# Local attention layers: each window step in four overlapped parts, q and k as halves of four heads, roots on VectorE

## The diff under test

The columns of wq and wk are put in another order on the host, so that a partition holds one half (32 features) of a head and four heads share a tile; the two halves of the same head are then in two tiles on the same partitions, and the rotation is elementwise work (`rotated`). The sums of squares are made compact: GpSimd adds the squares of the two halves, and PE multiplies them, as weights, with four columns of `blk32`, which gives 16 numbers for each token. VectorE takes the inverse root by 12 chained instructions on 128x16 elements. That of q is the scale of the exponential; that of k goes back through two transposes (`spread`) and is multiplied on. Scores are made of 16 products of 32 rows for all 8 heads at once, in four banks, where they were 8 of 64 rows in two goes. The step is put into another order on every engine: q of the window after next and k are projected around the scores, and output and sum of a window come one step later. The memsets at the start of the stage are gone.

```diff
-                pool.memset(kt[:, :, :, :], 0.0).then_inc(s_ini, 1)
-                pool.memset(v[:, :, :], 0.0).then_inc(s_ini, 1)
-                pool.wait_ge(s_ini, 2)
+                def squares_of(i, x):
+                    pool.wait_ge(s_sq, upto(i, 2, x + 1))
+                    pool.wait_ge(s_ss, i)
+                    pool.tensor_tensor(sqs[:, x, :], sq[:, x, A], sq[:, x, Bh], ALU.add).then_inc(s_sp, 1)
+                def turned_by(i, x):
+                    pool.wait_ge(s_x1, upto(i, 2, x + 1))
+                    pool.wait_ge(s_ad, max(0, upto(i - 1, 2, x + 1)))
+                    t_ = tab[:, 2 * x:2 * x + 1, WIN + off(i):2 * WIN + off(i)].to_broadcast([P, HM, WIN])
+                    pool.tensor_tensor(halves(ta[:, x]), halves(xe[:, x]), t_, ALU.mult).then_inc(s_a, 1)
+                    pool.wait_ge(s_a, upto(i, 2, x + 1))
+                    pool.wait_ge(s_rt, upto(i, 2, x + 1))
+                    if x == 0:
+                        pool.wait_ge(s_sc, 2 * att(i))
+                    out = tb[:, 1, :] if x else qt[:, :, :].rearrange("p m n -> p (m n)")
+                    pool.tensor_tensor(out, tb[:, x, :], ta[:, x, :], ALU.add).then_inc(s_ad, 1)
...
+                def body(i, attend, more, more2):
+                    if more:
+                        squares_of(i + 1, 1)
+                        turned_by(i + 1, 1)
+                    if more2:
+                        shifted(i + 2)
+                        squares_of(i + 2, 0)
+                        turned_by(i + 2, 0)
...
-                def squares(i, x):
-                    pe.wait_ge(s_sq, upto(i, 2, x + 1))
-                    pe.wait_ge(s_n, upto(i, 2, x))
-                    pe.matmul(p_ss[:, :], g["blk64"][:, :], sq[:, x, :], start=True, stop=True).then_inc(s_ss, 1)
-
-                def turn(i, x):
-                    pe.wait_ge(s_x1, upto(i, 2, x + 1))
-                    pe.wait_ge(s_rt, upto(i, 2, x))
...
+                def sums(i):
+                    pe.wait_ge(s_sp, upto(i, 2, 2))
+                    pe.wait_ge(s_x1, upto(i, 2, 2))
+                    for x in range(2):
+                        tok = slice(WIN - nq(i), WIN) if x == 0 else slice(0, WIN)
+                        for r in range(RN):
+                            ins = pe.matmul(p_q[0:tok.stop - tok.start, 8 * x + 4 * r:8 * x + 4 * r + 4], pairs(sqs[:, x, :])[:, r, tok],
+                                            g["blk32"][:, 0:P:32], start=True, stop=True)
+                    ins.then_inc(s_ss, 1)
+                def spread(i):
+                    pe.wait_ge(s_rk, i + 1)
+                    for r in range(RN):
+                        ins = pe.transpose(p_q[:, 256 + r * P:256 + (r + 1) * P], rk[:, 4 * r:4 * r + 4, :].rearrange("p h e -> p (h e)"), ident[:, :])
+                    ins.then_inc(s_kT, 1)
+                def scores(i):
+                    pe.wait_ge(s_ad, 2 * i + 1)
+                    pe.wait_ge(s_ke, i + 1)
+                    pe.wait_ge(s_ex, NE * att(i))
                     kw, last = nk(i) * P, slice(WIN - nq(i), WIN)
                     mk = mask[:, 0 if off(i) == 0 else 1 if off(i) == WIN else 2 + slot(i), 0:kw]
+                    for b in range(4):
+                        pe.matmul(p_s[0:nq(i), b, :].rearrange("p (r n) -> p r n", r=RN)[:, :, 0:kw], idb[:, last],
+                                  mk.rearrange("p (o n) -> p o n", o=1).to_broadcast([P, RN, kw]), start=True, stop=False)
+                    for r in range(RN):
+                        for ab in range(2):
+                            for b in range(4):
+                                own, last_one = slice(32 * b, 32 * b + 32), (r, ab) == (RN - 1, 1)
+                                ins = pe.matmul(p_s[0:nq(i), b, r * KW:r * KW + kw], qt[own, 2 * ab + r, last], kt[own, 2 * ab + r, 0:nk(i), :],
+                                                start=False, stop=last_one, tile_position=(32 * b, 0))
+                                if last_one and b % 2:
+                                    ins.then_inc(s_sc, 1)
...
+                def body(i, attend, more, more2):
+                    n, late = i + 1, i - 1 >= skip
                     if more:
+                        project_v(n)
+                        sums(n)
                     if attend:
                         transposes(i, 0)
+                    if late:
+                        output(i - 1, 0)
                     if attend:
                         transposes(i, 1)
+                    if late:
+                        output(i - 1, 1)
+                    if attend:
+                        transposes(i, 2)
                     if more:
+                        spread(n)
                     if attend:
                         values(i, 0)
+                        transposes(i, 3)
+                    if more2:
+                        project_q(i + 2)
                     if more:
+                        scores(n)
+                    if more2:
+                        project_k(i + 2)
                     if attend:
                         values(i, 1)
+                pe.wait_ge(s_ini, 1)
                 project_q(0)
                 project_k(0)
                 project_v(0)
+                sums(0)
+                spread(0)
+                project_q(1)
                 if skip == 0:
+                    scores(0)
+                project_k(1)
                 windows(body)
+                for n in range(DK):
+                    output(n_win - 1, n)
...
                 def square(i, x):
                     act.wait_ge(s_pq if x == 0 else s_pk, i + 1)
-                    act.wait_ge(s_ss, 2 * i)
-                    act.activation(sq[:, x, :], (p_q, p_k)[x][:, :], ACT.Square).then_inc(s_sq, 1)
+                    act.wait_ge(s_sp, max(0, upto(i - 1, 2, x + 1)))
+                    act.activation(sq[:, x, :], p_q[:, :], ACT.Square).then_inc(s_sq, 1)
                 def scaled(i, x):
-                    act.wait_ge(s_ad, 2 * i)
-                    act.wait_ge(s_ro, 2 * i)
-                    act.activation(xe[:, x, :], (p_q, p_k)[x][:, :], ACT.Copy, scale=gam[:, x:x + 1]).then_inc(s_x1, 1)
-
-                def roots(i):
-                    act.wait_ge(s_n, 2 * i + 2)
-                    act.activation(n2[:, :, :], n2[:, :, :], ACT.Ln, scale=float(2 ** LN_SHIFT)).then_inc(s_rn, 1)
-                    act.wait_ge(s_rn, upto(i, 2, 1))
-                    act.activation(n2[:, :, :], n2[:, :, :], ACT.Exp, scale=-0.5, bias=g["bias"][:, 1:2]).then_inc(s_rn, 1)
+                    act.wait_ge(s_a, max(0, upto(i - 1, 2, x + 1)))
+                    act.wait_ge(s_rt, max(0, upto(i - 1, 2, x + 1)))
+                    for n, part in enumerate((A, Bh)):
+                        own = gam[:, 2 + n:3 + n] if x else gam8[:, n:n + 1]
+                        ins = act.activation(xe[:, x, part], p_q[:, part], ACT.Copy, scale=own)
+                    ins.then_inc(s_x1, 1)
...
                 def exps(i, r, e):
+                    act.wait_ge(s_mx, upto(att(i), 2, e + 1))
                     act.wait_ge(s_tr, NJ * att(i))
                     q, kw = slice(0, nq(i)), nk(i) * P
                     for mi in range(MH):
+                        h = 4 * r + 2 * e + mi
+                        act.activation(pr[q, r, e, mi, 0:kw], p_s[q, 2 * e + mi, r * KW:r * KW + kw], ACT.Exp,
+                                       bias=nm[q, r, e, mi:mi + 1], scale=rr[q, i % 2, h:h + 1],
+                                       accum_out=sm[q, r, e, mi:mi + 1]).then_inc(s_ex, 1)
...
+                def sums_copy(i):
+                    act.wait_ge(s_o, upto(att(i), NJ, NJ))
+                    act.wait_ge(s_wo, att(i))
+                    act.activation(os_[:, :, 0:nq(i)], halves(p_o[:, :])[:, :, 0:nq(i)], ACT.Copy).then_inc(s_oe, 1)
+                def body(i, attend, more, more2):
                     if attend:
                         exps(i, 0, 0)
+                    if more:
+                        square(i + 1, 1)
+                        scaled(i + 1, 1)
+                    if attend:
                         exps(i, 0, 1)
+                    if i - 1 >= skip:
+                        sums_copy(i - 1)
                     if attend:
                         exps(i, 1, 0)
+                    if more:
+                        value_copy(i + 1)
+                    if attend:
                         exps(i, 1, 1)
+                        for j in range(1, NJ):
+                            turned(i, j)
+                    if more2:
+                        square(i + 2, 0)
+                        scaled(i + 2, 0)
...
-                def norms(i, x):
-                    dve.wait_ge(s_ss, upto(i, 2, x + 1))
-                    dve.wait_ge(s_qe if x == 0 else s_ke, i)
-                    dve.tensor_scalar(n2[:, x, :], p_ss[:, :], NORM2_MIN, None, ALU.max).then_inc(s_n, 1)
...
                 def rotated(i, x):
-                    dve.wait_ge(s_ro, upto(i, 2, x + 1))
```

(99 more changed lines are left out.)

223 lines of the change are left out of this document (77 added, 146 removed).

## What the kernel has to compute

```python
def l2norm(t):
    return t / jnp.clip(jnp.linalg.norm(t, axis=-1, keepdims=True), 1e-12)
def rotate_half(x):
    x1, x2 = jnp.split(x, 2, axis=-1)
    return jnp.concatenate([-x2, x1], axis=-1)
...
h = shift_token(x)
qkv = h @ wqkv
q, k, v = jnp.split(qkv, 3, axis=-1)
q, k, v = (to_heads(q), to_heads(k), to_heads(v))
q = l2norm(q) * qs
k = l2norm(k) * ksc
q = q * cos * scale + rotate_half(q) * sin * scale
k = k * cos / scale + rotate_half(k) * sin / scale
o = local_attention(q, k, v)      # softmax(8 q k^T) over 2 windows of 128 keys, masked
x = x + o @ wo
```

## Baseline

| what | before |
|---|---|
| time, median of 2 runs | 930.8 us (929.46 to 932.14) |
| profiled execution, its own time | 930.47 us |
| its span, slowest core | 928.6 us (cores 919.7 to 928.6) |
| PE, PEld busy, share of the span | 81%, 50% |
| DVE, ACT, POOL busy | 49%, 42%, 11% |

### Its profile

How to read it: one execution, slowest core, us unless ns; L and a number is a source line. 1 busy time by engine, 2 the same in 40 slices (tenths; PEclk the granted TensorE clock), 3 DMA queues, 4 the chain that set the end, 5 groups by cost and what they waited for, 6 DMA issues and landing times. The chain is left out here.

```text
span 928.6 us, 12085 instructions; the slowest of 8 cores (919.7 to 928.6 us)
## 1 busy us (share of the span) xinstructions
PE 755.3 (81%) x4172; PEld 460.5 (50%) x4172; DVE 453.2 (49%) x1158; ACT 386.3 (42%) x841; POOL 100.3 (11%) x120
## 2 busy tenths in 40 slices
PE   5956998999658888879888394789985987999687
PEld 2512343333226877655445142546753765666465
DVE  2759788842234545651184625256661313466323
ACT  2420555566433345230331432466662315476341
POOL 1060000000000000000000000334220012234000
PEclk9875899999969999779899777899998988799989
DMA  7360930000300000010000250500000000000000
GB/s 238 135 145 10 155 101 1 2 3 1 136 1 1 1 1 1 1 48 0 1 1 1 80 192 0 193 1 1 1 1 1 1 0 1 1 1 1 1 1 23
DMA packets 24284, 34.46 MB, mean 37 GB/s; under 512 B 4840, under 2 KB 15720, under 8 KB 24096
## 3 DMA queue, kind: packets, MB, share of 16 engines
q1 hardware_dynamic: 24224, 33.69, 12.9%
HBM read 28.31 MB, written 3.70 MB: 34 GB/s over the span
## 5 line engine op out<-in xcount | busy, mean ns | idle before, releaser
L759 ACT ACTIVATE ca_pt<-ca_p_s 128x512 f32<-128x512 f32 (+3 forms) x192 | 79.4, 496 | 82.4 <-PE ca_p_s L660 68.0
L623 PE MATMUL ca_p<-ca_ks,ca_qs 96*128 96x512 bf16 (+3 forms) x152 | 51.3, 362 | 17.8 <-PEq L96 7.8
L777 DVE CUSTOM_DVE_ANT_0 g_Y<-ca_p,g_mqk 128x256 f32<-128x256 f32 (+3 forms) x98 | 45.3, 490 | 19.4 <-PE ca_p L623 13.1
L657 PE MATMUL ca_p_s<-ca_qs,ca_ks 99*128 99x512 bf16 (+3 forms) x192 | 52.0, 340 | 2.3 <-DMA ca_qs<-ca_mt 2.1
L1564 ACT ACTIVATE lo_pr<-lo_p_s,lo_nm 128x256 f32<-128x256 f32 (+1 forms) x80 | 35.9, 460 | 36.7 <-DVE lo_nm L1632 36.6
L623 PEld LDWEIGHTS ca_p<-ca_ks,ca_qs 96*128 96x128 bf16 x152 | 14.5, 101 | 59.8 <-DVE ca_mp L777 26.3
L669 PE MATMUL ca_p_o<-ca_pt,ca_vg 128*32 128x512 f32 (+3 forms) x384 | 42.5, 516 | 1.2 <-DVE ca_osb L804 0.7
L1632 DVE TENSOR_REDUCE lo_nm<-lo_p_s 128x2 f32<-128x512 f32 (+1 forms) x40 | 24.7, 659 | 32.4 <-PE lo_p_s L1445 32.4
L1399 PE MATMUL lo_p_q<-lo_gx,g_lo_wq 128*128 128x128 f32 x176 | 28.9, 333 | 13.8 <-POOL lo_gx L1375 13.8
L780 DVE TENSOR_REDUCE ca_mp<-ca_p 128x1 f32<-128x512 f32 x54 | 35.2, 681 | 6.2 <-PE ca_p L623 5.8
L1381 POOL TENSOR_TENSOR lo_ta<-lo_xe,g_tab 128x512 f32<-128x512 f32 x22 | 27.9, 1270 | 76.1 <-ACT lo_xe L1545 74.8
(11 more groups left out here) (349 smaller groups left out, 1685.8 us busy)
## 6 DMA issues: line engine op xcount, KB each, us to landing
g_ml_w<-in_mlp_w_dram SPq DMA_DIRECT2D x2, 1536.0 KB, 13.2
ca_qs<-part_dram SPq DMA_DIRECT2D x18, 128.0 KB, 4.7
ca_ks<-part_dram SPq DMA_DIRECT2D x18, 128.0 KB, 6.5
g_wmod<-in_wmod_dram SPq DMA_DIRECT2D x1, 1536.0 KB, 15.1
part_dram<-sp_part SPq DMA_DIRECT2D x6, 256.0 KB, 2.7
part_dram<-g_part SPq DMA_DIRECT2D x6, 256.0 KB, 2.5
g_tab<-in_tab_dram SPq DMA_DIRECT2D x1, 1536.0 KB, 11.3
g_ml_w<-in_mlp_w_dram SPq DMA_DIRECT2D x2, 768.0 KB, 13.7
```

What stands on the lines that cost most here:

```text
L623: pe.matmul(bank[:, 0:c1 - c0], qs[r][0:R0, j, t * P:(t + 1) * P], ks[r][0:R0, j, c0:c1], start=True, stop=True).then_inc(s_s1, 1)
L657: ins = pe.matmul(p_s[j][:, c0:512], ks[u][0:R0 + 3, j, kt * P:(kt + 1) * P], qs[u][0:R0 + 3, j, n * 512 + c0:(n + 1) * 512], start=True, ...
L759: act.activation(pt[:, st % 2, j, c0:512], p_s[j][:, c0:512], ACT.Exp).then_inc(s_ex, 1)
L777: ins = dve.tensor_tensor_reduce(kept[:, n % 2, 0:c1 - c0], bank[:, 0:c1 - c0], mqk[:, 512 - (c1 - c0):512], 1.0, -3.0e38, ALU.add, ALU.ma ...
```

## Timing with the edit

The kernel now needs 0.77% more time.

| what | before | changed |
|---|---|---|
| time, median (10 and 11 runs) | 931.3 us | 936.5 us |
| ratio, 95% interval | 1 | 1.0077 (1.0058 to 1.0097) |
| profiled execution, its own time | 930.47 us | 935.93 us |
| its span, slowest core | 928.6 us | 934.1 us |
| steady step, core 4 | 19.1 us | 18.6 us |

The kernel became slower by 0.8%. The ratio leaves out the executions in which the cores of one die ran slower at a lower granted clock, so it is not the quotient of the two medians. The steady steps are shorter by half a microsecond, the starts of both layers are longer.

A forecast was written before the change was run, and what follows sets the result against it. The prediction took TensorE's work to bound the local stages: -2.3 us a step gives -21 us for nine full steps, the two starts -8 us, sum -29 us. It forecast 902 us, range 884 to 922.

The forecast's parts named there:

- 21 from nine steps: Local stages: each of nine full steps shortens by 2.3 us, together -21 us.
- 8 from two starts: Starts of both layers: memsets, table loads and four early products go, some 4 us each with the short step, -8 us.
- TensorE sets the pace, so 4.1 us of products taken out shorten the step: Steady step: TensorE, busy 19.11 of 20 us, is the limit; four 512-column products at 1.02 us each go, -4.1 us.
- all off the path: Steady step, ScalarE: two table loads of 1.28 us each, with Ln and Exp, go without counting towards the step time.
- The third transposition waits behind the roots, 0.5 us: Steady step: the third transposition now has to wait for VectorE's inverse roots, priced at 0.5 us.
- The 2.3 us taken off a step: Steady step: it goes from 19.1 us to about 17 us, counted as -2.3 us.
- TensorE's 17 us: Steady step: TensorE's work becomes about 17 us a step, above VectorE's total near 13 us.
- -4.1 + 1.2 + 0.3 + 0.7: TensorE's step: products out -4.1 us; eight compact-sum instructions 1.2, two transposes about 0.3, sixteen more score instructions +0.7 us.
- VectorE's total: Steady step: VectorE loses maxima, rotations and a scaling, gains 12 chained instructions (2.4 us) plus a copy; stays near 13 us.
- The prediction's other side: Steps: unoverlapped 32-row scores and stalls around VectorE's roots give 20.5 us, kernel 944 us; slower by over 2%, chance 0.07.
- The small sums: Steady step, TensorE: eight small instructions for the compact sums of squares at 0.15 us each add 1.2 us.

## Afterwards

### Why the prediction was wrong

Forecast were 902 us, a gain of 29 us (21 from nine steps, 8 from two starts); measured were 936.5 us beside 931.3 us, a loss of 0.8%. The steps gave 17 us less than forecast and the starts 18 us less, so both halves failed.

**Main cause.** TensorE was relieved as planned, but the new order ties each step into one loop through VectorE and TensorE, and the starts, where little overlaps, became longer by more than the steps gave. In the changed kernel TensorE is busy 15.7 us of a steady step of 18.6 us; in the kernel before it was 18.5 of 19.1 us. Of the expected 21 us the steps gave 4.3: from the first scores to the MLP the layers took 93.1 and 94.3 us on core 4, and 94.3 and 97.4 us before. The starts up to the first scores took 40.0 and 20.4 us in place of 29.1 and 18.2 us: 13.1 us more. The memsets left out gave back 1.6 us in front of each layer (from the stage's first instruction to the first projection 0.9 us in place of 2.5 us). The sum is -4.3 + 13.1 - 3.2 = +5.6 us on core 4, and 4.2 to 6.3 us on the eight cores. The unchanged MLP between the layers took 1.4 us more on their mean, at a lower granted clock in its first half. Together that is 6.9 us, and the ratio of 1.0077 stands for 7.2 us. With six of the twelve root instructions left out, GpSimd's passes cut and TensorE's idle time in the start filled, the changed kernel ran at 0.971 of the kernel before.

**"TensorE sets the pace, so 4.1 us of products taken out shorten the step" was the wrong step.** TensorE's busy share in the old steps was read as the limit. With those four products cut to 32 columns in the old kernel, and nothing else changed, 2.6 us of TensorE's work were gone, and the step fell from 19.1 to 17.8 us only. The old step was a chain, beside which TensorE's 18.5 us of work just fitted: 9.7 us of TensorE from the scores to k's projection, 6.5 us of ScalarE for squares, copies, Ln and Exp with their two table loads, 2.3 us of VectorE's products with the roots, 0.6 us to the next scores. That is 19.06 us. Of the four products only one stood in TensorE's stretch of it. The table loads, 1.28 us each, did, although the prediction had them "all off the path". The new order takes this chain apart and puts another in its place.

**"The third transposition waits behind the roots, 0.5 us" was the mis-sized term, and it is missing from the sum.** The 2.3 us taken off a step go from 19.1 us to below TensorE's 17 us; with the half microsecond it is 19.1 - 17 - 0.5 = 1.6 us, for nine steps 14 us and not 21. The terms for TensorE's work (-4.1 + 1.2 + 0.3 + 0.7) also make -1.9 us and not -2.3. So some 7 us of the miss are arithmetic. But the step had to be walked around the loop: scores, 2.4 us until VectorE starts the maxima, 11.2 us of VectorE to the third normalisation, 5.1 us of TensorE to the next scores. That is 18.6 us, whatever TensorE could do besides. With six of the twelve root instructions left out, 6 x 0.21 us, the step fell by 1.2 us: the roots were on the path, instruction for instruction.

**VectorE's total was near the forecast, its place was not.** Forecast were 13 us a step, measured 13.7. But the rotation by halves had no term of its own: one of its two products of 256 elements took 1.49 us twice a step, as GpSimd worked in the same moment; with GpSimd's passes cut it took 0.41 us and the step fell by 1.1 us. The kernel before had shown the like, on core 4:

```profile
646.30 1.26 POOL L1385 TENSOR_TENSOR lo_tb<-lo_tb,lo_ta 128x512 f32<-128x512 f32 x1
...
646.62 1.49 DVE L1625 SCALAR_TENSOR_TENSOR lo_qt<-lo_tb,lo_n 128x512 f32<-128x512 f32 x1 [0.75 <-ACT lo_n L1551]
...
648.04 0.77 DVE L1627 TENSOR_TENSOR lo_kt<-lo_tb,lo_n 128x512 f32<-128x512 f32 x1
```

Two products of one size, 1.49 us behind the start of GpSimd's pass and 0.77 us after it. The Trainium skill, on the page SBUF — State Buffer, section "SBUF: two separate sides", says that a VectorE instruction with two inputs in SBUF and a GpSimd instruction that reads SBUF exclude each other for the length of a whole instruction. The trace agrees: 1.49 us beside GpSimd, 0.41 us with its passes cut.

**The starts had the wrong sign.** Forecast was a gain of 8 us from memsets, table loads and four early products. Those products had been work for TensorE between q, k and the next q. Without them it idled for 4.4 us at a time, its granted clock was 0.67 in the first layer's start, in place of 0.91, and five groups of projections took 3.59 to 3.78 us each; before, only the first did (3.76 us) and the next three took 1.95 to 2.05 us. Filling the idle time with products of no use raised the clock to 0.83 and gave 4.1 us back. The Trainium skill, page TensorE: Matmul & The Clock Gate, Part 1, says that the clock follows how busy the engine has been lately; the trace agrees in direction: 2.08 us for a group after a filler, 3.78 us for the same group after a wait. The other 6.8 us are argued from the traces and not shown by a run of their own. With the fillers the second window's q came 16.0 us after the first, 13.6 us before the change, as it now waits until the roots of the first window have left the bank that they share. And from there to the first scores it was 19.9 us, 15.5 us before the change, as q of the third window and the masks stand ahead of them. Part of these is still clock, as two groups of q took 3.48 and 2.73 us. With the root chain and GpSimd's passes cut too, this start took 28.2 us, at a granted clock of 0.91. Each cut alone helped as well: 4.5 us with six root instructions fewer, 6.5 us with GpSimd's passes cut, but each also raised the granted clock, to 0.74 and 0.77. So clock, roots and GpSimd's passes overlap here, and their shares are open.

**What held.** The prediction's other side was a step of 20.5 us, by slow scores and by a stall of TensorE around VectorE's roots. The scores as 32 instructions of 32 rows took 2.01 us for all eight heads, where the old two groups took 1.13 us each, so they weren't slow; the stall was the mechanism that came, smaller than 20.5 us. The small sums took 0.95 us for eight instructions, forecast 1.2. TensorE's work came to 15.7 us, forecast 17.

What stays open is how the 10.9 us of the first layer's start divide, beyond the 4.1 us that the filled idle time gave back, and what the new order alone, without the new arithmetic, would have cost or given: no run separates the two.

### What to carry to other kernels

Price a new order by walking once around its loop, from one release to the same release a step later, with every instruction that its engine must finish on the way; the busy share of the fullest engine is only the floor. Before taking work from the fullest engine, thin that work alone and look how far the step falls: here 1.3 us of the 2.6 us taken off. And count the first step apart: what is hidden in a steady step is bare there, and TensorE, left with gaps there, ran its projections in 3.75 us where they took 1.95 us in the steady steps.

### What was not expected of the hardware

- A VectorE product of 128x256 fp32 took 1.49 us beside a GpSimd pass and 0.41 us alone; where GpSimd started second, its passes took 1.50 and 1.78 us in place of 1.27 us, so in these rows the loss goes to whoever comes second.
- Products without use made the kernel's stages shorter: the two layers took 239.7 us in place of 247.8 us with eight useless products in the first layer's start and five in the second's.
- The exponential of 128x256 took 0.56 to 0.63 us with its scale read from a tile, 0.46 to 0.48 us with a constant scale before. No run changes the scale alone.
